# Order of delta's copy, of the residual and of the first injections in a selective-scan recurrence, and of attention's first round

**Profile.** How to read it: one execution, slowest core, us unless ns; L and a number is a source line. 1 busy time by engine, 2 the same in 40 slices (tenths; PEclk the granted TensorE clock), 3 DMA queues, 4 the chain that set the end, 5 groups by cost and what they waited for, 6 DMA issues and landing times. The chain is left out here.

```text
span 1915.6 us, 32761 instructions
## 1 busy us (share of the span) xinstructions
PE 1617.7 (84%) x9596; PEld 1040.1 (54%) x9597; DVE 1479.5 (77%) x2444; ACT 1097.1 (57%) x2470; POOL 1243.0 (65%) x920
## 2 busy tenths in 40 slices
PE   7787877778788777884578999998999999999997
PEld 5454544445454444452246666665677555555686
DVE  6899899999999999999856888887634444444488
ACT  5777777787778777775324555554422333333325
POOL 2988888899888888988756788883411333333300
PEclk9899999999899999987679999998999999999999
DMA  8645455444545544445246665443155222222262
GB/s 228 143 102 125 110 133 132 99 105 98 121 111 133 133 116 106 98 103 138 63 111 158 187 178 165 147 141 95 60 196 207 85 85 85 85 85 85 73 264 88
DMA packets 179287, 238.30 MB, mean 124 GB/s; under 512 B 24715, under 2 KB 115726, under 8 KB 177071
## 3 DMA queue, kind: packets, MB, share of 16 engines
q1 hardware_dynamic: 160606, 200.64, 40.6%
q0 software_dynamic: 9888, 27.80, 4.1%
q10 hardware_dynamic: 8656, 8.18, 1.5%
HBM read 172.15 MB, written 65.90 MB: 124 GB/s over the span
## 5 line engine op out<-in xcount | busy, mean ns | idle before, releaser
L709 DVE TENSOR_TENSOR_SCAN ps_h<-ps_h,inject 128x1024 f32<-128x1024 f32 x160 | 365.8, 2287 | 24.5 <-ACT ps_h L540 24.5
L370 POOL TENSOR_TENSOR inject<-common,bc_n 128x2048 f32<-128x2048 f32 x63 | 285.4, 4542 | 86.3 <-issue 65.4
L370 POOL TENSOR_TENSOR inject<-dx_n,bc_n 128x2048 f32<-128x2048 f32 x64 | 290.1, 4545 | 0.0
L540 ACT ACTIVATE ps_h<-delta_n,a_neg 128x256 f32<-128x256 f32 x512 | 213.1, 462 | 64.0 <-DVE hc L722 44.3
L1522 ACT ACTIVATE expT<-ps_t 128x512 f32<-128x512 f32 x256 | 148.8, 595 | 175.8 <-PE ps_t L2025 174.3
L540 ACT ACTIVATE ps_h<-common,a_neg 128x256 f32<-128x256 f32 x512 | 211.9, 463 | 45.2 <-DVE hc L722 35.1
L1673 DVE TENSOR_REDUCE neg_max<-ps_s 128x2 f32<-128x512 f32 x256 | 173.0, 680 | 83.1 <-PE ps_s L2014 80.9
L379 POOL TENSOR_TENSOR h_pool<-h_pool,bc_n 128x1024 f32<-128x1024 f32 x96 | 226.5, 2360 | 0.0
L709 DVE TENSOR_TENSOR_SCAN h_pool<-ps_h,inject 128x1024 f32<-128x1024 f32 x96 | 218.6, 2277 | 7.1 <-ACT ps_h L540 4.3
L2679 PE MATMUL ps_uh<-arena,s_xT 128*128 x440 | 210.3, 601 | 5.0 <-issue 4.9
L2383 POOL DMA_INDIRECT token_results<-common,e_y_row x82 | 80.1, 976 | 189.1 <-DVE common L2532 189.1
(11 more groups left out here) (338 smaller groups left out, 3523.7 us busy)
## 6 DMA issues: line engine op xcount, KB each, us to landing
common<-dup_rows SPq DMA_DIRECT2D x120, 256.0 KB, 6.0
bc_n<-bc_rows SPq DMA_DIRECT2D x64, 256.0 KB, 4.6
delta_n<-dup_rows SPq DMA_DIRECT2D x64, 256.0 KB, 4.6
dx_n<-dup_rows SPq DMA_DIRECT2D x64, 256.0 KB, 7.6
arena<-slot_rows SPq DMA_DIRECT2D x110, 136.0 KB, 2.1
arena<-token_results SPq DMA_DIRECT2D x8, 1536.0 KB, 18.5
dup_rows<-delta SPq DMA_DIRECT2D x32, 256.0 KB, 4.3
dup_rows<-dx SPq DMA_DIRECT2D x32, 256.0 KB, 4.5
```

The costliest lines, as they stand in the source:

```text
L370: nc.gpsimd.tensor_tensor(inject[:, at:at + 2, :, :], dx_n[c // 2][:, None, :, c % 2, :].to_broadcast([P, 2, JB, L]), bc_n[b % 2][:, 0, nq ...
L540: last = nc.scalar.activation(ps_h[k % 2][:, j, :], delta_n[c // 2][:, j, c % 2, :], ACT.Exp, scale=a_neg[:, c, nq, j:j + 1])
L709: nc.vector.tensor_tensor_scan(out.rearrange("p j t -> p (j t)"), ps_h[k % 2][:, :, :].rearrange("p j t -> p (j t)"), inject[:, k % RING, ...
```

**Old kernel.**

| | before |
|---|---|
| time, median of 3 runs | 1912.72 us (1912.65 to 1913.75) |
| profiled execution: its own time / its span | 1917.45 us / 1915.6 us |
| TensorE busy | 1617.7 us (84%) |
| VectorE busy | 1479.5 us (77%) |
| ScalarE busy | 1097.1 us (57%) |
| GpSimd busy | 1243.0 us (65%) |
| scans of the recurrence, 256 in all | 365.8 us to ps_h and 218.6 us to h_pool |

**Reference program.**

```python
# recurrence ("attn"), E = 512 channels, N = 16 states
x = resid * rsqrt(mean(resid**2) + EPS) * norm_w
skip, x = x @ skip_w.T, silu(causal_conv(x @ in_w.T) + conv_b)
delta = softplus(x @ Wd1.T @ Wd2_w.T + Wd2_b);  Bm, Cm = x @ WB.T, x @ WC.T
def step(h, inp):                                  # scanned over the 256 tokens
    h = exp(d_l[:, :, None] * -exp(A_log)) * h + (d_l * x_l)[:, :, None] * B_l[:, None, :]
    return h, einsum('ben,bn->be', h, C_l)
y = (ys + x * W_D) * silu(skip) @ out_w.T          # + resid
x = layernorm(x + resid + y)
# cross attention on ctx, 16 heads of 16, with rope on q and k
x = layernorm(x + softmax(Q @ K.T / 4) @ V @ Wo.T + bo)
# 15 experts, the best 3 of each token, and a shared expert
x = layernorm(x + experts(x) + shared(x))
```

**Patch.** In the recurrence ScalarE copies the first half of delta ahead of the second half's softplus logarithm in iteration 8, not behind it. TensorE projects the output of the sequence before in iteration 2 ahead of the sums, not in iteration 3 behind them; VectorE does residual and row statistics together in iteration 4, and the next two steps in iterations 5 and 6. GpSimd makes the first two injections of every sequence by one instruction each (before, only of the first sequence). In attention the second half of q's first stack is issued at the end of the recurrence, V's copy comes ahead of the split of q, the split goes step by step over three heads, and x2 is turned in head 13, not 12.

```diff
         def inject_count(k):
-            return 1 if k == 0 else k // 2 + 2
+            b, i = divmod(k, ITERS)
+            return b * (ITERS // 2 + 1) + (1 if i == 0 else i // 2 + 2)
...
-            stack(qk.Qs, 0, qk.q_dram, Q_ORDER)
+            for c in range(DC):
+                stack(qk.Qs, c, qk.q_dram, Q_ORDER)
...
-                if p == 0:
+                if i == 0:
                     for n in range(2):
-                        nc.gpsimd.tensor_tensor(inject[:, n, :, :], dx_n[0][:, :, 0, :],
-                                                bc_n[0][:, 0, n:n + 1, :].to_broadcast([P, JB, L]),
+                        nc.gpsimd.tensor_tensor(inject[:, at + n, :, :], dx_n[0][:, :, 0, :],
+                                                bc_n[b % 2][:, 0, n:n + 1, :].to_broadcast([P, JB, L]),
...
+                if front and i == 8:
+                    take_delta(b + 1, 0)
                 if front and i in (6, 8):
                     softplus_log(b + 1, (i - 6) // 2)
                 if tail and i == 7:
                     layernorm_root(b - 1)
-                if front and i in (8, 10):
-                    take_delta(b + 1, (i - 8) // 2)
+                if front and i == 10:
+                    take_delta(b + 1, 1)
...
-            rows = (residual, row_stats, row_mean, row_var, None, square_root, newton, row_scale, row_shift)
+            rows = {4: (residual, row_stats), 5: (row_mean,), 6: (row_var,), 10: (square_root,), 11: (newton,),
+                    12: (row_scale,), 13: (row_shift,)}
...
-                if b > 0 and 5 <= i < 14 and rows[i - 5] is not None:
-                    rows[i - 5](b - 1)
+                if b > 0:
+                    for step in rows.get(i, ()):
+                        step(b - 1)
...
+                if tail and i == 2:
+                    project_out(b - 1)
                 sums(b, i)
...
-                if tail and i == 3:
-                    project_out(b - 1)
...
-            stack_q(0, 1)
...
-                    if real(b - 2) and h == 12:
+                    if real(b - 2) and h == 13:
                         take_x2T(b - 2)
...
                     if b == 0 and h == 4:
-                        split_q(2)
-                    if b == 0 and h == 5:
                         v.wait_ge(late_got, LATE)
                         take_v(0)
+                    if b == 0 and 4 <= h < 4 + PARTS:
+                        split_q(2, h - 4)
...
-                    if real(b - 2) and h == 12:
+                    if real(b - 2) and h == 13:
                         if real(b + 1):
                             pe.wait_ge(v_made, b + 2)
...
```

More of the change, by code:

```diff
@@ L830, in _ @@
                 split(q_rows[n], q_parts[n], 18 + 4 * (AHEAD + n), qk.q_split)
-            for step in rows:
-                if step is not None:
+            for steps in rows.values():
+                for step in steps:
                     step(B - 1)
@@ L1654, in set_pads, with split_q @@
                 nc.vector.memset(X[:, :, D + NE:XW], 0.0).then_inc(pads_set, 1)
[L1656 to L1666, removed]
+            q_chain = Chain(v, pads_set, PADS, 4)
+            def split_q(b, step):
+                if step == 0:
+                    v.wait_ge(q_made, b + 1)
+                    if b >= 1:
+                        v.wait_ge(q_saved, 16 * b)
+                if step < PARTS - 1:
+                    q_chain.link(nc.vector.tensor_copy(q_parts[:, :, step, :], QT[:, :, :]))
+                    q_chain.link(nc.vector.tensor_tensor(QT[:, :, :], QT[:, :, :], q_parts[:, :, step, :], ALU.subtract))
+                else:
+                    q_chain.close()
+                    nc.vector.tensor_copy(q_parts[:, :, step, :], QT[:, :, :]).then_inc(q_split, 1)
             def row_max(b, h):
```

**Outcome.**

| | before | after |
|---|---|---|
| time, median (lowest to highest) | 1913.24 us (1912.65 to 1918.9) | 1888.78 us (1887.23 to 1897.32) |
| profiled execution: its time / its span | 1917.45 / 1915.6 us | 1888.86 / 1887.1 us |
| mean period of sequences 1 to 14 | 55.58 us | 54.17 us |
| a round of attention at its steady pace | 24.02 us | 23.26 us |

What follows compares the result with a forecast made beforehand. The prediction took VectorE to set the recurrence's pace. From 1913 us it took 23 for the recurrence (about 25, less 2 for extra injection starts) and 8 for attention (4 and 4), giving 1882 us, range 1866 to 1902.

Steps and rivals of the forecast that it cites:

- VectorE sets the pace: Recurrence: VectorE's scans, weighings and small steps follow almost without a break; two breaks, together 2.44 us per sequence of about 55.2 us.
- the first break: Recurrence: VectorE's 1.31 us wait for ScalarE's decay before the sixth scan, which residual and row statistics can fill.
- The 1.65 us a sequence: Recurrence: dx starts near 418.4, not 420.04, behind delta's earlier copy; first break's gain included, about 25 us over 15 sequences.
- The single injections: Recurrence, GpSimd: same multiplications in halves, scans show no wait for injections; no gain, 2 us off for extra starts.
- x2 turned a head later: Attention: TensorE waits 13 times, 10.2 us in all, before turning x2; 4 us gained, part of the wait returning elsewhere.
- Attention's first round: Attention: earlier stacking of q, and TensorE's 5.4 us wait for V behind q's undivided split; 4 us gained.
- The prediction's way to a slower kernel: Recurrence: output projection delays sums, db and decays; new VectorE wait of some 1.5 us per sequence, about 1930 us; slower 0.06.

**Why the prediction was right, and where its sizes were off.**

The prediction was 1882 us with 1866 to 1902 us; measured were 1888.78 us. The direction was right and so were the main places, the recurrence and x2's turn; the size was 24.5 us where 31 were forecast (23 from the recurrence, 8 from attention).

**The main cause.** The recurrence is held by a chain that closes from one sequence to the next: dx, its way through DRAM, the first injections, GpSimd's weighings, TensorE's sums and the projection for db, ScalarE's decays and softplus, delta, and dx again. In a sequence of the kernel before each link waits for the one ahead of it: GpSimd has no idle time from the injections to its third weighing, TensorE waits 1.47 us for that weighing ahead of db, ScalarE 2.59 us for db, and dx 1.13 us for delta. Putting delta's copy ahead of three softplus instructions shortened this chain. It is the necessary part of the change: made alone it took the kernel from 1913.85 to 1903.93 us, while the other order of residual and output projection, made alone, left it at 1914.41 us. The two were not run together without the rest; of the whole gain of 24.5 us, some 8 us belong to attention by the traces and none measurably to the single injections, so about 16 us are left for the two, 6 more than the sum of what each gave alone. That VectorE alone is not the limit was shown by an exchange of two transfers: with dx spread over the partitions ahead of delta's first half, and all engines' work the same, the changed kernel went on to 1872.75 us, and the stretch from dx to the injections from 14.27 to 9.76 us. How much of that step is slack in the chain, and how much that its projections no longer meet TensorE's lower clock (below), is open.

**"VectorE sets the pace."** This first step of the prediction was incomplete. VectorE showed only two breaks a sequence, 1.31 and 1.13 us of 55.24, but it was in step with the chain, not ahead of it. With the first break filled alone, sequences at full clock went only from 55.24 to 54.95 us, and the wait before dx grew from 1.13 to 1.73 us. The prediction was saved by the way it counted: it did not add the breaks to 2.44 us, but took the earliest start of dx that ScalarE's decay leaves, 1.65 us ahead of the old one, and let the first break be contained in it. That is a link of the chain.

**The 1.65 us a sequence.** The prediction counted a dx that starts 1.65 us earlier in each sequence. Over all inner sequences that was too much: the period, first scan to first scan, fell from 55.24 us (the twelve undisturbed ones of before) to a mean of 54.17 us, 1.07 us (mean against mean, with before's two longer ones, 1.41). What is missing stands in sequences in which TensorE's granted clock fell at two places. In eight of the fourteen the mean granted clock of the first 5 us was 0.50 to 0.66; each of them has a new wait of VectorE for a decay before the third scan, 0.40 to 1.02 us, and they lasted 54.16 us in the mean. In three others it was 0.53 to 0.58 during the projection for db, with a wait of 1.07 to 1.77 us before the eighth scan and a mean of 55.08 us. The last three, at 1.00 in both places, lasted 53.68, 53.19 and 52.90 us. In the kernel before only two sequences had such a stretch (0.71 and 0.50 in the first 5 us), the two that lasted 57.38 and 57.93 us. The kernels with only x2's turn or only attention's first round put back have the same recurrence; in the three traces together eleven sequences are at 1.00 in both places, and their mean is 53.54 us, 1.70 below 55.24. So at full clock the term had its forecast size, and the lower clock, which the prediction did not count, took back a third of it.

Two starts of a sequence of the changed kernel, the first of 54.61 and the second of 52.90 us: behind the stretch and its length stand the busy times of TensorE, its weight loads, VectorE, ScalarE and GpSimd with their instructions, then the granted clock, the DMA share and GB/s.

```profile
591.99:596.99 5.00, 5.00 (x24) 2.73 (x16) 4.91 (x4) 2.05 (x5) 5.00 (x2) 0.51 1.06 210
756.01:761.01 5.00, 5.00 (x40) 3.19 (x32) 4.91 (x4) 3.83 (x9) 5.00 (x2) 1.00 1.01 207
```

VectorE's timeline of the first, its third scan:

```profile
598.79 2.29 DVE L713 TENSOR_TENSOR_SCAN h_pool<-ps_h,inject 128x1024 f32<-128x1024 f32 x1 [1.02 <-ACT ps_h L542]
```

Windows of the same kernel around the projection for db of two sequences, in the same columns:

```profile
719.00:723.00 4.00, 4.00 (x16) 2.07 (x16) 3.97 (x6) 0.00 (x0) 4.00 (x1) 0.60 0.00 0
774.00:778.00 4.00, 3.53 (x21) 2.28 (x14) 3.96 (x5) 1.69 (x6) 4.00 (x1) 1.00 0.03 8
```

TensorE's timeline of the same kernel, that projection in both sequences:

```profile
718.96 0.64 PE L934 MATMUL ps_y<-h_pool,sel 128*32 128x256 f32 x8 [1.81 <-POOL h_pool L381]
719.53 3.53 PE L888 MATMUL ps_a<-u,w_db 128*96 128x256 f32 x8
...
773.84 0.64 PE L934 MATMUL ps_y<-h_pool,sel 128*32 128x256 f32 x8 [1.80 <-POOL h_pool L381]
774.41 1.97 PE L888 MATMUL ps_a<-common,w_db 128*96 128x256 f32 x8
```

VectorE's timeline of the first of the two sequences, its eighth scan:

```profile
725.07 2.30 DVE L713 TENSOR_TENSOR_SCAN ps_h<-ps_h,inject 128x1024 f32<-128x1024 f32 x1 [1.65 <-ACT ps_h L542]
```

At 719 us the mean granted clock is 0.60, so most of this stretch ran at 1.2 and not at 2.4 GHz, behind a wait of 1.81 us for GpSimd, which the other sequence has too (1.80); the same eight matmuls take 3.53 us, not 1.97, and the eighth scan waits 1.65 us for a decay that stands behind db. That sequence lasted 55.43 us. The Trainium skill, "TensorE: Matmul & The Clock Gate", Part 1, says that the array's clock passes through a gate with two states, half and full; the two durations here, a factor of 1.8 apart, agree with that. That the slow stretches account for the missing 0.6 us is read from how the sequences fall into these groups; no run moved the clock by itself.

**The single injections.** The prediction gave their halves nothing and took 2 us off for the extra starts. With the pair put back the changed kernel took 1887.9 us, no measurable difference; two halves take 4.69 us and a pair 4.54. The first scans had no wait for injections to lose.

**x2 turned a head later.** The prediction took 4 us, because it expected a part of the 10.2 us of waits to come back elsewhere. Almost nothing came back: rounds fell from 24.02 to 23.26 us, 0.76 us where the longest wait had been 0.8, and the rounds behind the first two took 9.2 us less in all. With the turn put back into head 12 alone, the rounds were 24.02 us again and took 8.0 us more in all, though the kernel's times, which scattered by 11 us, could not tell the difference.

**Attention's first round.** The prediction took 4 us, from an earlier stacking of q and a split in three steps, and the traces show no gain clear of their scatter. TensorE's wait of 3.8 us for q's rows became a start of the phase 3.0 us later, as the last phase now issues twelve transfers (5.82 us) and not six (2.82 us) before it can end. The wait of 5.4 us behind the undivided split of q went too; yet from the last sequence's first scan to attention's third round the kernel took 118.27 us before and 118.15 us after, and over eight traces the two ways have means of 116.9 and 116.2 us, each within a range of 3 to 4 us. That attention as a whole gave the forecast 8 us or a little more is luck: one of its two terms of 4 us was too small by about 5, the other stood for next to nothing.

**Slower after all?** The prediction's way to a slower kernel was the output projection, now ahead of the sums, holding up the sums, db and the decays: a new wait of some 1.5 us in each of 15 sequences (which would be about 1935 us, not the 1930 it gave). In the time this did not come about: made alone, the new order of residual and projection cost nothing (ratio 0.9999, 0.9985 to 1.0012). But such a wait did appear in three of the fourteen inner sequences, made alone (0.62 to 2.00 us before the eighth scan) and in the changed kernel (1.07 to 1.77 us), each time where the eight matmuls for db took 2.83 to 3.53 us at a lower clock. With the old order, in the kernel before and with delta's copy alone, they took 1.97 us in every inner sequence.

**What to carry to other kernels.**

Where work for the next turn of a loop is prepared beside this one, follow the chain once around through all engines and transfers: if no link of it has time to spare, it sets the period, an engine that is nearly always busy may only be in step with it, and a break filled on that engine can open again further on, as here 1.0 of 1.31 us did. A break is worth something where it lies on the chain, and the cheapest link is often an order of two things on one queue: ScalarE's copy behind three instructions, or one transfer behind another. Where a gain falls short, sort the turns of the loop by the granted clock at the links of the chain before the schedule is blamed: here the turns at full clock had the forecast gain. A wait at the start of a phase is not gained by moving its transfers to the end of the phase before, when that phase can't end without having issued them.

**What was not expected of the hardware.**

Exchanging the issue order of two spreads of four transfers each, issued from one queue, brought the first one's use 4.5 us forward (14.27 to 9.76 us from dx), more than the 1.8 us that their issuing takes. The rest lies in the landing: the last of dx's four transfers of 256 KB landed 8.9 us after its issue when it stood behind delta's four, and 5.5 us after it when it stood ahead of them; delta's last took 5.7 us ahead and 8.5 us behind. The injections start 0.1 us after dx's last landing in both kernels. The Trainium skill, "DMA: Bandwidth & Descriptors", section on queues, rings and completion order, says that descriptors of a ring are consumed in ring order; the traces agree so far as the spread that is issued first is also the one that lands first.

Executions of one kernel scattered by up to 11 us (1888.45 to 1899.25 us with x2 turned early) where the attention rounds of the traces repeat within 0.02 us: a difference of 8 us that the times could not tell was plain in the rounds. The recurrence is where the traces scatter: the same recurrence had a mean period of 54.17, 54.45 and 53.86 us in three traces, up to 9 us over 15 sequences, with 11, 11 and 9 of 14 sequences at a lower clock in one of the two places.
